# Weight lows of q, k and v on VectorE, banks of their products in the bank table, logits summed on TensorE

## The chip, the cores and the metric

One Trainium2 chip. The kernel runs on all 8 cores, each with two of the 16 sequences and all of the weights; no core talks to another. The metric is the device time in microseconds of the slowest core, and the median over the runs is taken.

## What is computed

`x` is (16, 1024, 256) float32. Two layers, each with a residual and a layer norm:

```python
# 1. a gated recurrence (RG-LRU)
u = x @ Wi.T + bi
g = sigmoid(x @ Wg.T + bg)
h[t] = g[t] * h[t-1] + (1 - g[t]) * u[t]
x = layernorm(x + h @ Wo.T + bo)
# 2. attention whose projections are a mixture of 8 experts
logits = normalized(x) @ normalized(sim_matrix) - sigmoid(gates)
mask = logits > 0                    # a token without an expert takes its best two
weights = softmax(relu(logits) where mask)
q = einsum('tc,ecd,te->td', x, q_proj, mask)     # the same for k and v, D = 128
attn_out = softmax(causal(q k^T / sqrt(128))) v
final = einsum('td,edc,te->tc', attn_out, o_proj, mask * weights)
x = layernorm(x + final)
```

## The kernel before

**Precision.** Products are made of a high part and a low part of each operand (`split`: high x high, low x high, high x low). So every operand has a high, made by ScalarE as a rounded copy, and a low, which is the operand minus its high. For the expert weights of q, k and v the parts are float16 in `wqkv`, scaled by 256 (`UP`), and each matrix is made in two halves of 4 experts (128 x 1024). `w_high n part` makes a high, `w_low n part` a low. Of the six lows of q, k, v (n = 0, 1, 2; part = 0, 1), VectorE makes only the first, `w_low 0 0` (L926). GpSimd makes the other five (`POOL_LOWS`, L1255). [...]

**Tiles and stages.** The tokens of a core run through in five chunks: chunks 0 and 1 have 256 tokens, chunks 2, 3 and 4 have 512. For each chunk the mixer (gate, inp, scan, x1_sum), layer norm (`ln`, `ln_apply`), transposition (`x1_turn`), `logits`, `route_mask`, `mask_turn`, eight masked copies of the turned x1 (`mask c e`) and the products `qkv c e o` (expert e, o = q, k, v) follow each other. The products of a chunk are the long work of TensorE; scores, softmax, P V and the output projection of earlier tokens run between them.

**Order.** It is written out by hand in `STEPS`, one list for all engines. Each engine walks the list and takes the steps of which it has a part; within an engine nothing overtakes. Around the change the list reads (chunk 0's products; the steps behind a bar follow that product):

```python
x1_turn 0 0 | x_bias 1 | x1_turn 0 1 | inp 2 0 | h_split 1 1 | w_high 1 0 | logits 0 | gate 2 1 | route_mask 0 | w_low 1 0 |
x1_sum 1 0 | tanh 2 1 | scan_in 2 0 | mask_turn 0 | x_bias 2 | ...
qkv 0 0 1 | scan 2 0 | scan 2 1 | x1_turn 1 0 | x1_turn 1 1
qkv 0 2 1 | h_split 2 1 | norm_root 1 | w_low 2 0 | w_low 0 1
qkv 0 3 1 | w_high 1 1 | logits 1
qkv 0 1 2 | route_mask 1 | w_high 2 1
qkv 0 2 2 | w_low 1 1 | x_load 3
qkv 0 4 0 | w_high 3 0 | x1_sum 2 0 | mask 0 5 | w_low 2 1 | mask 0 6 | mask 0 7 | mask_turn 1 | x_split 3 0 | ...
```

`qkv 0 e o` waits for the low of its half; all products of q and k of experts 0 to 3 stand ahead of those of v. The masks 0 4 to 0 7 write over the raw weights of q and k and wait for the low that reads them last.

**Lines.** L537 is every product of TensorE, L589 the transposes of x1, L605 the logits, L611 the transposition of the mask, L1000 `ln_apply`, L1006 the low of the turned x1, L1041 to L1068 `route_mask` (L1041 the reduction that is removed), L1076 the cast in `mask_turn`, L1118 the masked copies, L1261 `x_bias` on GpSimd (x plus the output bias), L1268 the start of `ln` on GpSimd. The PSUM banks of most steps are handed over by a table (`bank_use`, `count_banks`), which counts who filled and who freed a bank. The products `qkv` are not in it and wait by hand.

## Time and profile before

| | us |
|---|---|
| median of 3 runs | 294.72 |
| the runs | 294.18, 294.72, 296.13 |
| span of the profiled execution, slowest core | 293.0 |
| spans of its cores | 286.5 to 293.0 |

| engine, slowest core | busy us | share | instructions |
|---|---|---|---|
| TensorE, matmuls | 265.1 | 90% | 1562 |
| VectorE | 223.1 | 76% | 487 |
| ScalarE | 110.4 | 38% | 227 |
| GpSimd | 90.9 | 31% | 115 |

The profile is one execution, and its span is that of the slowest core from the first to the last instruction. An instruction counts as busy from when it starts on its engine until it ends, also where it stands still inside. The granted clock is 1.00 when TensorE runs at 2.4 GHz and 0.50 at 1.2 GHz. Matmuls overlap, so that the durations of single ones don't add up; a group of them is read from its start to its end. In the chain of waits each piece is the time for which the end of the kernel depended on that work.

### The profile page before, as it was taken

What the parts mean: (1) busy time and instruction counts of PE and PEld (TensorE: products, weight loads), DVE (VectorE), ACT (ScalarE), POOL (GpSimd) and SP (SyncE); (2) the same over time, 40 slices, a digit from 0 to 9 for tenths busy, and PEclk for the clock granted to TensorE, in tenths of its full rate; (3) what the DMA queues carried; (4) which work ended last, traced back from release to release, by engine and by line L of the source; (5) the groups of instructions that cost most, each with busy time, mean ns of one, the idle gap of its engine ahead of it and who ended that gap; (6) DMA issues with size and microseconds to landing.
All of it is one profiled execution on the core that took longest, in us unless ns stands there. A gap on an engine that the chain in (4) does not pass through costs nothing.

```text
span 293.0 us, 4505 instructions; the slowest of 8 cores (286.5 to 293.0 us)
## 1 busy us (share of the span) xinstructions
PE 265.1 (90%) x1562; PEld 180.6 (62%) x1562; DVE 223.1 (76%) x487; ACT 110.4 (38%) x227; POOL 90.9 (31%) x115
## 2 busy tenths in 40 slices
PE   6693868779999999999999999999999999998990
PEld 1692646648888755576675665546665565666880
DVE  3288999987995989867978759477896447767785
ACT  3544644800314244143424241313442334345550
POOL 4366727503400070022410130002331233331475
PEclk9579768959999999999999999999999999999996
DMA  5679910202002500031000000120000000012201
GB/s 113 199 204 287 293 37 0 75 20 55 0 1 34 184 1 2 0 105 42 1 2 0 0 2 0 48 99 0 1 0 2 0 0 2 20 51 75 73 20 54
DMA packets 12886, 15.41 MB, mean 53 GB/s; under 512 B 1472, under 2 KB 9024, under 8 KB 12864
## 3 DMA queue, kind: packets, MB, share of 16 engines
q1 hardware_dynamic: 12864, 15.12, 17.5%
q8 instruction: 13, 0.21, 0.3%
q14 instruction: 9, 0.07, 0.1%
HBM read 12.99 MB, written 2.13 MB: 52 GB/s over the span
## 4 chain that ended last, share of the span: by engine, by line
PE 72%; DVE 17%; issue 2%; POOL 1%; ACT 0%; POOLq 0%; DVEq 0%
PE banks L537 66%; DVE x L1000 3%; PE banks L673 3%; DVE xm L1118 2%; DVE x L1180 1%; PE banks L589 1%; DVE hbuf L960 1%; DVE rt L1047 1%; DVE vbuf L1051 1%; DVE vbuf L1052 1%; PE banks L621 1%; DVE rt L1045 1%; DVE negmax L1138 1%; DVE st L982 1%; PE banks L605 1%
## 5 line engine op out<-in xcount | busy, mean ns | idle before, releaser
L537 PE MATMUL banks<-xm,wqkv 128*128 128x512 f16 (+1 forms) x720 | 138.0, 343 | 0.3 <-DVE xm L1118 0.3
L537 PEld LDWEIGHTS banks<-xm,wqkv 128*128 128x128 f16 x720 | 69.2, 100 | 52.2 <-issue 6.8
L1288 POOL TENSOR_TENSOR side<-side,tmp 128x256 f32<-128x256 f32 x48 | 38.0, 792 | 124.0 <-ACT tmp L867 121.2
L537 PE MATMUL banks<-wo_e,a 128*128 128x512 f32 x192 | 55.1, 421 | 0.0
L537 PEld LDWEIGHTS banks<-wo_e,a 128*128 128x128 f32 x192 | 35.4, 189 | 9.1
L1118 DVE TENSOR_TENSOR xm<-x1t,mk 128x2048 f16<-128x2048 f16 (+1 forms) x40 | 39.6, 1018 | 0.1
L1180 DVE SCALAR_TENSOR_TENSOR x<-banks,cw,x 128x256 f32<-128x256 f32 x64 | 30.8, 482 | 11.2 <-PE banks L537 8.4
L537 PE MATMUL banks<-xh,wr 128*128 128x512 f32 (+1 forms) x80 | 26.8, 426 | 3.8 <-DVE xl L933 2.4
L867 ACT ACTIVATE tmp<-banks,cw 128x256 f32<-128x256 f32 x48 | 20.6, 471 | 13.0 <-issue 12.6
L835 ACT ACTIVATE pt<-banks 128x512 f16<-128x512 f32 (+3 forms) x24 | 11.8, 490 | 33.7 <-PE banks L673 33.7
L1145 DVE TENSOR_TENSOR pt<-banks,pt 128x512 f16<-128x512 f32 (+3 forms) x24 | 13.3, 554 | 10.9 <-ACT pt L835 10.4
L537 PEld LDWEIGHTS banks<-xh,wr 128*128 128x128 f32 x80 | 17.0, 243 | 6.6 <-issue 3.8
L867 ACT ACTIVATE side<-banks,cw 128x256 f32<-128x256 f32 x16 | 7.6, 476 | 29.1 <-PE banks L537 17.3
L1268 POOL TENSOR_TENSOR vp<-mv,epsilons 128x4 f32<-128x4 f32 (+1 forms) x5 | 2.6, 517 | 50.7 <-DVE mv L993 50.7
L537 PE MATMUL banks<-qk 128*128 128x512 f32 (+3 forms) x72 | 16.6, 361 | 0.0
L761 ACT ACTIVATE gbuf<-banks,bias_gh 128x512 f32<-128x512 f32 (+1 forms) x10 | 6.0, 596 | 27.9 <-PE banks L537 27.9
L537 PE MATMUL banks<-xl,wr 128*128 128x512 f32 (+1 forms) x40 | 16.4, 410 | 0.0
L1138 DVE TENSOR_REDUCE negmax<-banks 128x1 f32<-128x128 f32 (+7 forms) x16 | 12.0, 748 | 3.1 <-PE banks L666 2.9
L537 PE MATMUL banks<-pt,v 128*128 128x128 f16 (+3 forms) x126 | 12.9, 257 | 1.1 <-DVE v L1132 1.1
L825 ACT ACTIVATE p<-banks,negmax 128x128 f32<-128x128 f32 (+7 forms) x16 | 11.8, 739 | 4.9 <-DVE negmax L1138 4.8
L537 PEld LDWEIGHTS banks<-qk 128*128 128x128 f32 x72 | 12.3, 189 | 2.2
L537 PEld LDWEIGHTS banks<-pt,v 128*128 128x128 f16 x126 | 8.9, 98 | 5.8 <-DVE v L1132 1.4
(142 smaller groups left out, 360.5 us busy)
## 6 DMA issues: line engine op xcount, KB each, us to landing
mk<-mask_rows SPq DMA_DIRECT2D x12, 256.0 KB, 3.7
x<-x SPq DMA_DIRECT2D x4, 512.0 KB, 10.1
y<-x SPq DMA_DIRECT2D x3, 512.0 KB, 2.9
pt<-o_proj SPq DMA_DIRECT2D x1, 1024.0 KB, 10.1
hbuf<-xt SPq DMA_DIRECT2D x4, 256.0 KB, 3.8
p<-w_mixer SPq DMA_DIRECT2D x3, 256.0 KB, 6.2
xm<-xt SPq DMA_DIRECT2D x4, 128.0 KB, 5.1
xm<-xt SPq DMA_DIRECT2D x2, 256.0 KB, 9.2
```

Of the source, the lines that this page charges most:

```text
L537: r = pe.matmul(dst, lhsT=w, rhs=m, start=first and n == 0, stop=last and n == len(pairs) - 1)
L673: r = pe.transpose(bank_of("p_turn", b, j, part)[:, n * P:(n + 1) * P], p32[:, j % 2, kt * P:(kt + 1) * P], ident[:, :])
L761: act.activation(gbuf[:, m, tok], bank_of("gate", c, m)[:, 0:tok.stop - tok.start], ACT.Tanh, bias=bias_gh[:, m:m + 1], scale=0.5).then_in ...
L825: act.activation(p32[:, j % 2, 0:w], bank_of("score", b, j)[:, 0:w], ACT.Exp, bias=negmax[:, g:g + 1], accum_out=psums[:, g:g + 1]).then_i ...
L835: act.activation(pt[:, 0, UT * part:UT * part + n, (j % UT) * P:(j % UT + 1) * P], bank_of("p_turn", b, j, part)[:, 0:n * P].rearrange("p ...
L867: act.activation(dst, bank_of("o_proj", b, j, part)[:, i * C:(i + 1) * C], ACT.Copy, scale=cw[:, j, 2 * part + i:2 * part + i + 1]).then_i ...
L1000: dve.tensor_scalar(x1[:, g, :], x1[:, g, :], mv[:, g, 0:1], rs[:, g:g + 1], ALU.subtract, ALU.mult).then_inc(sem("x1_ready"), 1)
L1118: dve.tensor_tensor(xm[:, e, :, tok], x1t[:, u % X1T_RING, :, tok], mk[:, e // 2, e % 2, tok].unsqueeze(1).to_broadcast([P, 2 * KC, tok.st ...
L1138: dve.reduce_max(negmax[:, g:g + 1], bank_of("score", b, j)[:, 0:w], AX.X, negate=True).then_inc(sem("max_found"), 1)
L1145: dve.tensor_tensor(dst[:, 1], bank_of("p_turn", b, j, part)[:, 0:n * P].rearrange("p (n q) -> p n q", n=n), dst[:, 0], ALU.subtract).then ...
L1180: dve.scalar_tensor_tensor(x1[:, NT * b + j, :], bank_of("o_proj", b, j, part)[:, i * C:(i + 1) * C], cw[:, j, 2 * part + i:2 * part + i + ...
L1288: pool.tensor_tensor(side[:, j % 2, :], side[:, j % 2, :], tmp[:, n % TMP_RING, :], ALU.add).then_inc(sem("side_added"), 1)
```

## The change

The five lows that GpSimd made are made by VectorE, at the same places in the list, in the form that `w_low 0 0` has; ScalarE's scaled copies go. All six lows count on one semaphore. `logits` sums the three products of high and low in PSUM (6 passes of 8 columns for a tile of 128 tokens, in place of 4 passes of 16 or 8 columns), and `route_mask` loses its first reduction: the multiplication by `rnorm` reads PSUM. The products `qkv` of the first expert stand in the bank table. Two steps of `p_turn` on ScalarE and on VectorE wait for the lows whose raw weights they write over. The diff, cut to its core:

```diff
 POOL_SPLITS = (1, 2)
-POOL_LOWS = (1, 2, 3, 4, 5)
...
         bank = 7
+    elif name == "qkv" and args[1] == 0 and CHUNKS[args[0]][1] == 0:
...
+        bank, signal = args[2], "vt_ready" if args[2] == 2 else "qk_split"
...
         ahead[step] = need
-        filled = f"full{banks[0]}"
-        count[filled] = count.get(filled, 0) + 1
-        full[step] = (filled, count[filled])
+        if step[0] != "qkv":
+            filled = f"full{banks[0]}"
+            count[filled] = count.get(filled, 0) + 1
+            full[step] = (filled, count[filled])
...
         def low_made(n, part):
-            at = 3 * part + n
-            if at in POOL_LOWS:
-                return "w_lows_by_gpsimd", POOL_LOWS.index(at) + 1
-            return "w_lows_by_vector", sum(d not in POOL_LOWS for d in range(at + 1))
+            return "w_lows", 3 * part + n + 1
...
                 for j in range(t.stop - t.start):
-                    dst = bank_of("logits", c)[:, j * 2 * E:(j + 1) * 2 * E]
...
-                    for n, (s, k) in enumerate(((0, 0), (0, 1), (1, 0), (1, 1))):
-                        w = 2 * E if s == 0 else E
-                        r = pe.matmul(dst[:, 0:w], lhsT=x1t[:, u % X1T_RING, s * KC + k, at], rhs=sn[:, k, 0:w], start=n == 0, stop=n == 3)
+                    pairs = [p for k in range(KC) for p in split(
+                        lambda s: x1t[:, u % X1T_RING, s * KC + k, at], lambda s: sn[:, k, s * E:(s + 1) * E])]
+                    r = passes(bank_of("logits", c)[:, j * E:(j + 1) * E], pairs)
...
                     wait(pe, *low_made(o, e // UT))
-                if c == 0 and e == 0:
...
-                    bank_read(pe, *(("gate", 2, 0), ("gate", 2, 1), ("spread", 3))[o])
...
-                    if o < 2:
-                        wait(pe, "qk_split", 2 * (u - 1) + o + 1)
-                    else:
-                        wait(pe, "vt_ready", u)
+                    bank_ready(pe, ("qkv", c, e, o))
...
                 act.wait_ge(sem(f"qkv_loaded{n}"), 16)
-                r = act.activation(wqkv[:, 0, n, :, :, :].rearrange("p e k d -> p (e k d)")[:, half], raw[n][:, half], ACT.Copy, scale=UP)
-                if 3 * part + n in POOL_LOWS:
...
-                    r = act.activation(raw[n][:, half], raw[n][:, half], ACT.Copy, scale=UP)
-                r.then_inc(sem("qkv_high"), 1)
+                act.activation(wqkv[:, 0, n, :, :, :].rearrange("p e k d -> p (e k d)")[:, half], raw[n][:, half],
+                               ACT.Copy, scale=UP).then_inc(sem("qkv_high"), 1)
...
                     bank_full(act, "pv", u - 1)
+                if b == 0 and (j, part) in ((0, 0), (UT, 1)):
+                    wait(act, "o_split", part + 1)
+                    wait(act, *low_made(2, part))
...
                     return
-                if 3 * part + n in POOL_LOWS:
-                    return
...
-                dve.scalar_tensor_tensor(low, raw[n][:, half], UP, high, ALU.mult, ALU.subtract).then_inc(sem(low_made(n, part)[0]), 1)
+                dve.scalar_tensor_tensor(low, raw[n][:, half], UP, high, ALU.mult, ALU.subtract).then_inc(sem("w_lows"), 1)
...
                 dve.reciprocal(rnorm[:, 2, 0:n], rnorm[:, 1, 0:n]).then_inc(sem("norm_step"), 1)
-            MASK_STEPS, SOFT_STEPS = 9, 4
+            MASK_STEPS, SOFT_STEPS = 8, 4
...
             def route_mask(c):
-                n, per_tile, quad, (logit, fb, rank, scaled, _), (top, idle, *_), maskb = router(c)
+                n, per_tile, quad, (logit, fb, rank, *_), (top, idle, *_), maskb = router(c)
...
-                dve.reduce_sum(scaled, bank_of("logits", c)[:, 0:n * 2 * E].rearrange("p (t s e) -> p t e s", t=n, s=2),
-                               AX.X).then_inc(free_signal("logits", c), 1)
+                wait(dve, "norm_step", 3 * c + 3)
+                dve.tensor_tensor(logit, bank_of("logits", c)[:, 0:n * E].rearrange("p (t e) -> p t e", t=n),
+                                  rnorm[:, 2, 0:n].unsqueeze(2).to_broadcast(per_tile), ALU.mult).then_inc(free_signal("logits", c), 1)
...
-                wait(dve, "norm_step", 3 * c + 3)
-                dve.tensor_tensor(logit, scaled, rnorm[:, 2, 0:n].unsqueeze(2).to_broadcast(per_tile), ALU.mult).then_inc(sem("mask_step"), 1)
+                dve.tensor_tensor(logit, logit, gate_sb[:, 2, :].unsqueeze(1).to_broadcast(per_tile), ALU.subtract).then_inc(sem("mask_step"), 1)
...
-                dve.tensor_tensor(logit, logit, gate_sb[:, 2, :].unsqueeze(1).to_broadcast(per_tile), ALU.subtract).then_inc(sem("mask_step"), 1)
-                after(c, 2)
...
-                after(c, 3)
+                after(c, 2)
...
+                after(c, 4)
...
+                dve.tensor_scalar(idle, top, 0.0, None, ALU.is_le).then_inc(sem("mask_step"), 1)
...
-                dve.tensor_scalar(idle, top, 0.0, None, ALU.is_le).then_inc(sem("mask_step"), 1)
-                after(c, 6)
...
-                after(c, 8)
+                after(c, 7)
...
-                after(c, 9)
+                after(c, 8)
...
                 wait(dve, "pth_ready", 12 * b + k)
+                if b == 0 and (j, part) in ((0, 0), (UT, 1)):
+                    wait(dve, "o_split", part + 1)
+                    wait(dve, *low_made(2, part))
...
                                    ALU.subtract).then_inc(sem(xl_made(c)[0]), 1)
-            def w_low(n, part):
-                if n == 3 or 3 * part + n not in POOL_LOWS:
-                    return
-                half = slice(part * 1024, (part + 1) * 1024)
-                pool.wait_ge(sem("qkv_high"), 3 * part + n + 1)
-                high, low = (wqkv[:, s, n, :, :, :].rearrange("p e k d -> p (e k d)")[:, half] for s in range(2))
-                pool.tensor_tensor(low, raw[n][:, half], high, ALU.subtract).then_inc(sem(low_made(n, part)[0]), 1)
...
                 pool.tensor_tensor(rs2[:, at], vp2[:, at], roots[:, E:E + n], ALU.pow).then_inc(sem("fin_rstd"), n)
-            walk(pool, {"w_prep": w_prep, "w_low": w_low, "sim_sum": sim_sum, "x_split": x_split, "x_bias": x_bias, "ln": ln, "norm_root": norm_root, "o_proj": o_proj_part, "fin": fin})
+            walk(pool, {"w_prep": w_prep, "sim_sum": sim_sum, "x_split": x_split, "x_bias": x_bias, "ln": ln, "norm_root": norm_root, "o_proj": o_proj_part, "fin": fin})
```

## Rows read from the trace of the kernel before

**Rows 1.** Spans and mean granted clocks of cores 1 and 3.
```profile
core 1: 287.9 us, clock 0.971
...
core 3: 293.0 us, clock 0.946
```

**Rows 2.** Busy time by stage, core 3; columns in the first line.
```profile
core 3: us, PE busy (x) PEld busy (x) DVE busy (x) ACT busy (x) POOL busy (x), PEclk, DMA share, GB/s
...
60.00:75.00 15.00, 14.35 (x91) 11.41 (x92) 11.77 (x32) 2.02 (x3) 4.40 (x5) 0.78 0.14 37
```

**Rows 3.** Chain of waits, core 3: start, us, engine, tile and line.
```profile
45.31 4.13 DVE x L1000 x2
49.45 2.37 DVE hbuf L960 x2
...
54.67 2.12 DVE vbuf L1051
56.80 2.15 DVE vbuf L1052
...
82.75 0.38 PE banks L605 x16
```

**Rows 4.** Timeline of GpSimd, core 3: start, us, line, tiles, idle time before.
```profile
34.55 2.37 POOL L1261 TENSOR_TENSOR x<-x,bias_o 128x1024 f32<-128x1024 f32 x1
...
45.03 2.13 POOL L1255 TENSOR_TENSOR wqkv<-pt,wqkv 128x1024 f16<-128x1024 f32 x1
...
56.60 2.18 POOL L1255 TENSOR_TENSOR wqkv<-pt,wqkv 128x1024 f16<-128x1024 f32 x1
70.44 0.56 POOL L1268 TENSOR_TENSOR vp<-mv,epsilons 128x4 f32<-128x4 f32 x1 [11.66 <-DVE mv L993]
```

**Rows 5.** Timeline of VectorE, core 3.
```profile
26.01 1.19 DVE L926 SCALAR_TENSOR_TENSOR wqkv<-xm,wqkv 128x1024 f16<-128x1024 f32 x1
28.08 0.74 DVE L1000 TENSOR_SCALAR x<-x,mv,rs 128x256 f32<-128x256 f32 x2 [0.88 <-POOL rs L1270]
...
32.99 1.63 DVE L1045 TENSOR_TENSOR rt<-rt,rnorm 128x16 f32<-128x16 f32 x1
34.65 2.29 DVE L1047 TENSOR_TENSOR rt<-rt,gate_sb 128x16 f32<-128x16 f32 x1
...
51.74 0.72 DVE L1006 TENSOR_TENSOR x1t<-banks,x1t 128x256 f16<-128x256 f32 x2
...
54.26 0.17 DVE L1045 TENSOR_TENSOR rt<-rt,rnorm 128x16 f32<-128x16 f32 x1
```

**Rows 6.** Timeline of TensorE, core 3.
```profile
44.20 4.33 PE L537 MATMUL banks<-xm,wqkv 128*128 128x256 f16 x30
...
52.76 3.43 PE L537 MATMUL banks<-xm,wqkv 128*128 128x256 f16 x30
...
60.36 0.29 PE L611 MATMUL banks<-identb,maskb 128*128 128x128 bf16 x1 [2.74 <-DVE maskb L1068]
60.94 5.30 PE L537 MATMUL banks<-xm,wqkv 128*128 128x256 f16 x24 [0.29 <-DVE xm L1118]
...
76.74 0.33 PE L589 MATMUL banks<-ident,x 128*128 128x128 f32 x1 [0.59 <-DVE x L1000]
```

**Rows 7.** Timeline of TensorE, core 1.
```profile
50.11 0.34 PE L605 MATMUL banks<-sn,x1t 128*128 128x16 f16 x8 [2.42 <-DVE x1t L1006]
50.31 3.44 PE L537 MATMUL banks<-xm,wqkv 128*128 128x256 f16 x30
...
58.48 2.79 PE L537 MATMUL banks<-xm,wqkv 128*128 128x256 f16 x24 [0.35 <-DVE xm L1118]
...
71.66 0.33 PE L589 MATMUL banks<-ident,x 128*128 128x128 f32 x1 [0.58 <-DVE x L1000]
```

**Rows 8.** Timeline of SyncE's DMA issues, core 3: the second load of x.
```profile
22.46 3.87 SPq L480 DMA_DIRECT2D x<-x  x1
```

**Rows 9.** DMA issues by tile: count, KB each, median us to landing.
```profile
x<-x SPq DMA_DIRECT2D x4, 512.0 KB, 10.1
...
mk<-mask_rows SPq DMA_DIRECT2D x4, 128.0 KB, 3.2
```

## The prediction

> **What bounds the kernel now.** I read the spans of the cores first [rows 1]. All cores do the same work, yet core 3 takes 293.0 us and core 1 only 287.9 us. The slower one has the lower granted clock. The busy time by stage of core 3 says where: from 60 to 75 us TensorE is busy 14.35 of 15 us, but the clock granted to it is only 0.78 [rows 2]. The chain of waits shows what lies ahead of that [rows 3]. Between 45 and 59 us it runs over VectorE, and three of its pieces are far too long for what they are. Two `ln_apply` instructions take 4.13 us, and two comparisons of 128x128 take 2.12 and 2.15 us.
>
> The timelines of GpSimd and VectorE explain the long pieces [rows 4, 5]. GpSimd makes five weight lows, two of which are shown, with 2.13 and 2.18 us. While one runs, a VectorE instruction with two SBUF operands, or an `ln_apply`, stands still until it ends. L1045 takes 1.63 us at 32.99 and 0.17 us at 54.26. Two L1000 take 0.74 us at 28.08, when no low runs, and 4.13 us of the chain from 45.31, under two lows. L1051 at 54.67 and L1052 at 56.80 are held by the last two. So a "busy" VectorE is here largely a waiting one.
>
> The Trainium skill, page SBUF — State Buffer, section "Who interferes with whom", says that GpSimd and VectorE share one pair of SBUF ports, that one of them holds it for a whole instruction, and that a VectorE instruction with two SBUF inputs needs it against a GpSimd one that reads SBUF. By that rule the trace agrees: L1052 ends at 58.95, the low under it at 58.78.
>
> The last view is TensorE's own timeline on cores 3 and 1 [rows 6, 7]. Both wait about 2.75 us for `route_mask` of chunk 1 (ahead of L611). On core 3 the next 24 matmuls take 5.30 us, on core 1 2.79 us: behind that wait one ran at 1.2 GHz, the other at 2.4. From there both march alike. From the end of the 24 (66.24 and 61.27) to the marked transpose of x1 of chunk 2 (L589 at 76.74 and 71.66) are 10.5 and 10.4 us, and from that transpose to the end of the span 216.3 and 216.2 us. So the time is decided ahead of it, and the rest is a constant unless the change adds to it.
>
> **The change, part by part, in core 3's times.** Five GpSimd lows go. With the free durations of what they held up (0.17, 2 x 0.33 and 2 x 0.2 us), 1.45 (L1045), 3.45 (L1000) and 3.85 us (L1051, L1052) of stillness go with them, 8.75 us in all. ScalarE loses five copies, behind which nothing on the chain waited. VectorE gains five lows of 1.19 us, the price of the one it makes already (L926 [rows 5]).
>
> Stage A, up to the cast of the first mask. `x_bias` of chunk 2 no longer has a low ahead of it on GpSimd, but it needs the second load of x, issued at 22.46 [rows 8]. Such loads land 10.1 us after issue in the median [rows 9]: 32.6. Its 2.37 us [rows 4] end at 35.0, so L1047 ends at 35.2 and not at 36.94: 1.7 us gained. If x landed earlier, another two-operand instruction would stand still, to about the same sum. Then `w_low 1 0` stands between `route_mask 0` and the cast: 1.2 us lost. Gain of the stage 0.45 us. The fused first step of `route_mask` saves a reduction of about 0.2 us, but L1047 waits for GpSimd anyway; the four more passes of `logits 0` lie under the same wait. Without that cover they would cancel each other.
>
> Stage B, the products of chunk 0. TensorE starts them 0.45 us earlier, at 43.75, and the first 30 matmuls take 4.33 [rows 6]: 48.1. `ln_apply 1` now needs 0.7 and not 4.13 us, so it ends at 45.5 and both scans (2.37 [rows 3]) at 47.9. The transposes of x1 start at 48.1. They and 18 matmuls (at 24 in 2.79, 2.1 us) bring TensorE to 50.45, and it has done logits at 50.8. VectorE gets the turned x1 at 48.75. From the first L1006 to L1045 it took 2.5 us (51.74 to 54.26 [rows 5]). I allow 0.4 us more, as ScalarE's copies of x1 and h now come in one row, and take off the reduction: 51.45. Here stand `w_low 2 0` and `w_low 0 1`, which end at 52.6 and 53.75. The products of v need the first; GpSimd had made it by 47.16 [rows 4]. So a new wait of TensorE appears, 50.8 to 52.6, 1.8 us, and behind it are queued all later products.
>
> Then 30 matmuls and `x1_sum 2 0` take 4.85 us as before (52.76 to 57.62, where the 2.74 us wait ahead of 60.36 begins [rows 6]): 57.45. On VectorE `route_mask 1` took 6.05 us from L1045 to the mask's transposition (54.26 to 60.3); without the two stills it is 2.2. The mask is there at 55.95, so that the wait of 2.74 us is gone. `w_low 1 1` ends at 57.1, `mask 0 5` (0.6 us) at 57.7, `w_low 2 1` at 58.85, `mask 0 6` at 59.45. TensorE waits 0.25 us for the first mask and about 1.1 us for the second. Its 24 matmuls end at 61.5 if the clock is full, where they ended at 66.24. That is 4.75 us gained: about 2.5 of them clock (5.30 less 2.79), 2.25 wait.
>
> Stage C. The cast of the second mask comes near 60.1. The store and the loads of the mask rows follow; a load takes 3.2 us to land [rows 9]. They are there at about 65, just when `mask 1 0` is due, 4 us behind the 24 matmuls. So the 10.4 us hold: the marked transpose comes at 61.5 + 10.4 = 71.9, not at 76.74.
>
> Behind it `logits` takes 24 passes a chunk in place of 16, in three chunks. Sixteen take 0.38 us of the chain [rows 3], so eight cost 0.19 and three chunks 0.6 us, in full, as TensorE is the bound there. If the halved width of some of them paid, it would be 0; if the added ones cost twice as much, 1.2. I take 0.6, the row's own rate. The three saved reductions and the new waits in `p_turn` (what they wait for lies far ahead in VectorE's own queue) are hidden under TensorE. The table of bank owners asks for the same releases of banks 0 to 2 as the waits written out did: nothing.
>
> Sum: -4.8 + 0.6 = -4.2 us; span 71.9 + 216.3 + 0.6 = 288.8. The profiled execution's span of 293.0 lies 1.7 under the median of 294.72. Forecast: 290.5 us.
>
> A sentence of the same page speaks against the change: VectorE's own low has two SBUF inputs, so by the rule it takes the pair from GpSimd for 1.19 us. GpSimd stands idle for 11.66 us ahead of 70.44 [rows 4], where the four late lows fall; by that the sum is unchanged.
>
> **Rivals.** *The clock falls in the new wait.* TensorE stops 1.8 us, and 0.25 and 1.1 us soon after. For: a stop of 2.74 us left it at 1.2 GHz on core 3. Against: core 1 stood 2.42 us ahead of its logits at 50.11, and the 30 matmuls behind took 3.44 us, the full rate. Price: a half-speed stretch like the old one, 2.5 us. Time 293.0, no change.
>
> *There is no clock to win.* If the slowest core of the measured runs is one whose clock, like core 1's, did not fall behind the old wait, 4.2 - 2.5 = 1.7 us are left: 293.0. Against: the slowest core is slow partly because its clock fell [rows 1].
>
> *Slower: VectorE still stands still.* If what holds L1000 and L1051 were not the lows, the chain would keep its long pieces and carry 4 x 1.2 = 4.8 us of moved lows and 0.6 of logits: 300. Or the moved lows stand still themselves: it turns slower where one costs VectorE over about 2.2 us instead of 1.19. For: L1047 took 2.29 us under an `x_bias` [rows 5], which stays on GpSimd. Against: none is due where the late lows run, and every long piece has a low beside it.
>
> *A greater gain.* The half-speed stretch of the first products (30 matmuls in 4.33, against 3.44 on core 1) shrinks too, and the narrow passes are cheap: 288.9 to 289.6.
>
> **How the numbers follow.** The forecast has 0.64, the clock that falls 0.14, no clock to win 0.11, slower 0.06, the greater gain 0.05. About 1%, 2.9 us, is what a measurement of this kernel can tell from no change. Forecast and greater gain lie beyond it, both cases of 293.0 within it: faster 0.69, same 0.25, slower 0.06. The range goes from the greater gain, 289.0, to those two cases at 293.0.
>
> **What would show it.** In the new profile no L1000 or L1051 lasts over 0.5 us ahead of 62 us. The low appears on VectorE six times, near 1.2 us. TensorE waits about 1.8 us for the low of v, its 2.7 us wait for the mask is gone, and the 24 matmuls take 2.8 us. From the marked transpose to the end are 216.9 us. I am wrong if the clock between 50 and 62 us falls to 0.5, if a moved low lasts over 2 us, or if the constant is none.

## The result, and the profile after

| | before | after |
|---|---|---|
| median, us | 294.68 (294.18 to 296.13, 4 runs) | 291.26 (290.65 to 292.7, 4 runs) |
| ratio, 95% interval | | 0.989 (0.985 to 0.993) |
| span of the profiled execution, slowest core | 293.0 (core 3) | 291.0 (core 0) |
| mean of the eight spans | 289.4 | 287.0 |

The changed kernel is 3.4 us faster, 1.1%; forecast were 290.5 us, 4.2 us faster, in a range of 289.0 to 293.0. The eight spans gained 2.4 us in the mean. The profiled execution is the longest of the four (292.7 us). The page of the profile gives the first view: VectorE has 221.2 us busy in place of 223.1, although it took over five lows. The stillness that went (8.75 us by the forecast) outweighs the five new lows. In the costliest groups two waits are new, with the values of the slowest core.

```profile
PE 264.6 (91%) x1594; PEld 180.8 (62%) x1594; DVE 221.2 (76%) x487; ACT 105.3 (36%) x222; POOL 79.7 (27%) x110
...
L537 PE MATMUL banks<-xm,wqkv 128*128 128x512 f16 (+1 forms) x720 | 137.4, 343 | 1.7 <-DVE wqkv L916 1.7
...
L1106 DVE TENSOR_TENSOR xm<-x1t,mk 128x2048 f16<-128x2048 f16 (+1 forms) x40 | 39.8, 1023 | 1.0 <-DMA mk<-mask_rows 1.0
```

VectorE's timeline after, core 0 (start, us, engine, line, operation, tiles). It answers to [rows 5] and the long pieces of [rows 3], which are of another core: compare durations and distances, not the clock times alone. In the changed kernel L916 is a low, L990 `ln_apply`, L1039 and L1040 the two comparisons, L1064 the cast, L1106 the masked copies and L1244 `x_bias`.

```profile
33.76 2.48 DVE L1040 TENSOR_TENSOR vbuf<-rt 128x128 f32<-128x128 f32 x1
...
37.50 1.22 DVE L916 SCALAR_TENSOR_TENSOR wqkv<-xm,wqkv 128x1024 f16<-128x1024 f32 x1
...
39.30 0.20 DVE L1064 CAST maskt<-banks 32x128 f16<-32x128 bf16 x1
...
45.08 0.73 DVE L990 TENSOR_SCALAR x<-x,mv,rs 128x256 f32<-128x256 f32 x2
...
51.76 1.21 DVE L916 SCALAR_TENSOR_TENSOR wqkv<-pt,wqkv 128x1024 f16<-128x1024 f32 x1
52.88 1.22 DVE L916 SCALAR_TENSOR_TENSOR wqkv<-xm,wqkv 128x1024 f16<-128x1024 f32 x1
...
54.43 0.29 DVE L1039 TENSOR_TENSOR vbuf<-rt 128x128 f32<-128x128 f32 x1
54.64 0.28 DVE L1040 TENSOR_TENSOR vbuf<-rt 128x128 f32<-128x128 f32 x1
```

The two `ln_apply` take 0.73 us, not 4.13, the two comparisons 0.29 and 0.28, not 2.12 and 2.15. The moved lows take 1.20 to 1.22 us, with one exception among the 40 of the eight cores, shown below.

Stills are left under `x_bias`, the instruction of GpSimd that stayed. The one of chunk 2 (2.54 us from 33.55) holds the comparison at 33.76 for 2.48 us. The forecast left the place of this still open and fixed its sum. On core 6 it fell on a moved low: `w_low 1 0` starts 0.04 us behind `x_bias` and takes 3.40 us. The transposed mask waits for it there; core 6 was not among the slowest (286.0 us). The `x_bias` of the next chunk holds the four `ln_apply` of chunk 2, core 0: 3.42 us, where two free ones take 0.73. It did so before as well (3.42 us from 73.27 on core 3), and it ends just ahead of the marked transpose, which waits 0.58 us for it. Neither forecast nor change touched this still; what moving `x_bias` would give was not measured.

VectorE and GpSimd after, core 6, and then core 0:

```profile
31.88 3.40 DVE L916 SCALAR_TENSOR_TENSOR wqkv<-xm,wqkv 128x1024 f16<-128x1024 f32 x1
...
31.84 2.35 POOL L1244 TENSOR_TENSOR x<-x,bias_o 128x1024 f32<-128x1024 f32 x1 [4.58 <-DMA x<-x]
```

```profile
69.14 3.42 DVE L990 TENSOR_SCALAR x<-x,mv,rs 128x256 f32<-128x256 f32 x4
...
70.06 2.35 POOL L1244 TENSOR_TENSOR x<-x,bias_o 128x1024 f32<-128x1024 f32 x1
```

TensorE after, core 0 and then core 1; they answer to [rows 6] and [rows 7].

```profile
44.10 4.51 PE L537 MATMUL banks<-xm,wqkv 128*128 128x256 f16 x30
...
53.02 5.12 PE L537 MATMUL banks<-xm,wqkv 128*128 128x256 f16 x30 [1.73 <-DVE wqkv L916]
...
59.46 2.78 PE L537 MATMUL banks<-xm,wqkv 128*128 128x256 f16 x24
...
72.62 0.33 PE L589 MATMUL banks<-ident,x 128*128 128x128 f32 x1 [0.58 <-DVE x L990]
```

```profile
51.26 3.45 PE L537 MATMUL banks<-xm,wqkv 128*128 128x256 f16 x30 [1.73 <-DVE wqkv L916]
...
58.03 2.14 PE L537 MATMUL banks<-xm,wqkv 128*128 128x256 f16 x18 [0.91 <-DVE xm L1106]
...
70.51 0.33 PE L589 MATMUL banks<-ident,x 128*128 128x128 f32 x1 [0.59 <-DVE x L990]
```

The wait of 2.75 us for `route_mask` is gone on all cores. The new wait for the low of v is there, 1.73 us (2.31 on cores 5 and 7), and its clock has fallen on cores 0 and 7: 30 matmuls in 5.12 us instead of 3.45. The marked transpose comes at 72.62, forecast 71.9. From the cast of the first mask to it the eight cores took 34.4 to 37.5 us before and 31.5 to 33.3 after, 3.8 us less in the mean.

What remains of the miss lies behind that transpose. From it to the end were 216.17 to 216.43 us on all eight cores before; 216.9 were forecast; after, they are 217.61 to 217.69 on six cores and 218.38 and 218.37 on cores 0 and 2. Three places account for it.

*Logits.* Each of the three chunks behind the marked transpose costs 0.20 us more (0.75 us for 24 passes, 0.55 for 16). That is the 0.6 of the forecast.

*The rows of the mask.* Only on cores 0 and 2, VectorE's timeline has a wait for the DMA that brings `mk` for the first masked copy of chunk 2, 0.96 and 0.97 us. There core 0 falls 0.75 us behind core 3; 0.7 of it are left at the end.

```profile
93.59 1.23 DVE L1106 TENSOR_TENSOR xm<-x1t,mk 128x2048 f16<-128x2048 f16 x1 [0.96 <-DMA mk<-mask_rows]
```

*The last 15 us.* On all cores 15.1 to 15.4 us passed before from the last transposes of `p_turn` to the end, after 16.0. There ScalarE copies the transposes of `p_turn` into `pt` (L835, after it L827) and scales products of the output projection into `tmp` and `side` (L867, after it L859). ScalarE's timeline of core 1 before, then after:

```profile
271.93 1.44 ACT L867 ACTIVATE tmp<-banks,cw 128x256 f32<-128x256 f32 x3
273.40 0.60 ACT L835 ACTIVATE pt<-banks 128x512 f16<-128x512 f32 x1
```

```profile
271.38 1.20 ACT L859 ACTIVATE tmp<-banks,cw 128x256 f32<-128x256 f32 x3
273.12 0.60 ACT L827 ACTIVATE pt<-banks 128x512 f16<-128x512 f32 x1 [0.55 <-PE banks L665]
```

The transposes that this copy waits for start at 272.71 before and 272.15 after. The copy follows 0.69 us behind them before and 0.97 us after. A pause of nearly this size is there before too, but among the three scalings (1.44 us instead of 1.20), where nobody waited. VectorE's and GpSimd's timelines show what the 0.28 us do, before and then after, core 1:

```profile
275.67 0.43 DVE L1188 TENSOR_TENSOR x<-x,side 128x256 f32<-128x256 f32 x1
...
279.79 0.42 DVE L1188 TENSOR_TENSOR x<-x,side 128x256 f32<-128x256 f32 x1
...
275.73 2.90 POOL L1288 TENSOR_TENSOR side<-side,tmp 128x256 f32<-128x256 f32 x3
279.93 2.62 POOL L1288 TENSOR_TENSOR side<-side,tmp 128x256 f32<-128x256 f32 x3 [1.30 <-ACT tmp L867]
```

```profile
275.39 0.78 DVE L1179 TENSOR_TENSOR x<-x,side 128x256 f32<-128x256 f32 x1
...
279.50 0.96 DVE L1179 TENSOR_TENSOR x<-x,side 128x256 f32<-128x256 f32 x1
...
275.17 2.65 POOL L1271 TENSOR_TENSOR side<-side,tmp 128x256 f32<-128x256 f32 x3
279.44 2.48 POOL L1271 TENSOR_TENSOR side<-side,tmp 128x256 f32<-128x256 f32 x3 [1.63 <-ACT tmp L859]
```

Before, VectorE's sum of `x` and `side` starts 0.06 and 0.14 us ahead of GpSimd's instructions and takes 0.42. After, GpSimd's start first, by 0.22 and 0.06 us, and the sum takes 0.78 and 0.96. The second loses 0.54 us on the path to the end, with the 0.28 us that makes 0.8. The Trainium skill, page SBUF — State Buffer, section "Who interferes with whom", says: "Issue order, not op shape, decides who blocks." By that rule the trace agrees: 0.06 us of order turn 0.42 us into 0.96.

The chain of waits after, core 1, has these pieces in it: "issue" where nothing is waited for, then the two long sums.

```profile
272.80 0.32 issue
273.12 0.61 ACT pt L827
...
275.39 0.80 DVE x L1179
...
279.50 0.97 DVE x L1179
```

### The profile page after: what moved, and what is told of

It reads as the page before. It is cut to its first block, busy times and chain, and to the rows that moved or that the text cites. A ratio compares the mean times of both kernels' runs of the same rounds, so it can differ in the third digit from the quotient of the medians.

```text
span 291.0 us, 4563 instructions; the slowest of 8 cores (282.2 to 291.0 us)
## 1 busy us (share of the span) xinstructions
PE 264.6 (91%) x1594; PEld 180.8 (62%) x1594; DVE 221.2 (76%) x487; ACT 105.3 (36%) x222; POOL 79.7 (27%) x110
## 3 DMA queue, kind: packets, MB, share of 16 engines
q1 hardware_dynamic: 12864, 15.12, 18.5%
HBM read 12.99 MB, written 2.13 MB: 52 GB/s over the span
## 4 chain that ended last, share of the span: by engine, by line
PE 74%; DVE 13%; issue 3%; ACT 1%; POOL 1%; POOLq 0%; DVEq 0%; ACTq 0%
PE banks L537 68%; PE banks L665 3%; DVE xm L1106 2%; DVE x L990 2%; DVE x L1171 2%; PE banks L589 1%; DVE vbuf L1040 1%; DVE x L1179 1%; PE banks L620 1%; DVE negmax L1126 1%; DVE wqkv L916 1%; DVE st L972 1%; PE banks L644 0%; DVE st L1181 0%; DVE x L969 0%
## 5 line engine op out<-in xcount | busy, mean ns | idle before, releaser
L1106 DVE TENSOR_TENSOR xm<-x1t,mk 128x2048 f16<-128x2048 f16 (+1 forms) x40 | 39.8, 1023 | 1.0 <-DMA mk<-mask_rows 1.0
L859 ACT ACTIVATE tmp<-banks,cw 128x256 f32<-128x256 f32 x48 | 20.4, 471 | 12.9 <-issue 12.6
L827 ACT ACTIVATE pt<-banks 128x512 f16<-128x512 f32 (+3 forms) x24 | 11.8, 490 | 35.2 <-PE banks L665 35.2
L859 ACT ACTIVATE side<-banks,cw 128x256 f32<-128x256 f32 x16 | 7.6, 475 | 28.9 <-PE banks L537 17.1
L665 PE MATMUL banks<-ident,p 128*128 128x128 f32 x72 | 11.9, 274 | 1.2 <-DVE pt L1136 1.2
```

The lines of the kernel that those rows point to most:

```text
L665: r = pe.transpose(bank_of("p_turn", b, j, part)[:, n * P:(n + 1) * P], p32[:, j % 2, kt * P:(kt + 1) * P], ident[:, :])
L827: act.activation(pt[:, 0, UT * part:UT * part + n, (j % UT) * P:(j % UT + 1) * P], bank_of("p_turn", b, j, part)[:, 0:n * P].rearrange("p ...
L859: act.activation(dst, bank_of("o_proj", b, j, part)[:, i * C:(i + 1) * C], ACT.Copy, scale=cw[:, j, 2 * part + i:2 * part + i + 1]).then_i ...
L1106: dve.tensor_tensor(xm[:, e, :, tok], x1t[:, u % X1T_RING, :, tok], mk[:, e // 2, e % 2, tok].unsqueeze(1).to_broadcast([P, 2 * KC, tok.st ...
```

## The experiments

Eleven kernels ran. Ratios are to the kernel before on the same chip. "Rest" is the time from the marked transpose to the end, "tail" that from the last transposes of `p_turn` to the end, both without the cores that wait for mask rows.

| kernel | median us | ratio, 95% | rest | tail |
|---|---|---|---|---|
| before | 294.68 | | 216.2 | 15.2 |
| changed kernel | 291.26 | 0.989 (0.985 to 0.993) | 217.6 | 16.0 |
| only the lows moved | 290.78 | 0.987 (0.982 to 0.992) | 216.2 | 15.2 |
| only the logits | 294.67 | 1.001 (0.999 to 1.003) | 216.8 | 15.2 |
| only table and waits | 294.74 | 1.001 (0.998 to 1.003) | 216.2 | 15.2 |
| changed, ScalarE's copies kept | 290.84 | 0.989 (0.984 to 0.994) | 216.8 | 15.2 |
| changed, 1 idle wait | 290.01 | 0.984 (0.981 to 0.987) | 216.8 | 15.2 |
| changed, 2 idle waits | 289.63 | 0.985 (0.983 to 0.987) | 216.8 | 15.2 |
| changed, 4 idle waits | 290.4 (one run) | | 216.8 | 15.2 |
| lows moved, 4 idle waits | 290.85 | 0.986 (0.981 to 0.991) | 217.0 | 16.0 |
| lows, v's low early | 289.7 | 0.986 (0.983 to 0.988) | 216.3 | 15.2 |
| lows, new order | 289.08 | 0.983 (0.980 to 0.985) | 216.2 | 15.2 |
| before, GpSimd's lows in quarters | 293.51 (one run) | | 216.2 | 15.2 |

Single cores have a tail of 15.9 in four of these kernels: one each of the changed kernel with ScalarE's copies kept, with 1 and with 4 idle waits, and of the lows in quarters. In three groups of runs the kernel before had medians of 294.39, 294.24 and 294.91 us, so small differences are read from the ratios.

### The parts alone

```diff
-POOL_LOWS = (1, 2, 3, 4, 5)
+POOL_LOWS = ()
```

> The kernel before with the weight lows alone moved to VectorE; logits, bank table and the waits in p_turn stay as before. Theory A (the lows are the gain, the logits cost 0.2 us a chunk on TensorE from chunk 2 on, and the last 0.8 us of loss behind the marked transpose belong to ScalarE's instruction stream): the stills of L1000 and L1051 are gone, TensorE waits about 1.7 us for the low of v, and from the marked transpose of x1 of chunk 2 to the end it is 216.3 us, or 217.1 if ScalarE's pause near the end falls on the chain here too. Time 290.0 to 290.7. Rival B (the gain comes from the shorter route_mask of the new logits): 293 or more. Rival C (the loss in the tail belongs to the logits): 216.3 us for the last part, for certain.

290.78 us, 0.1 above its forecast. All of the gain is here. The rest stays 216.2 us and ScalarE's copy starts 0.70 us behind its transposes. The wait for the low of v is 1.83 us, 2.41 on some cores, and behind it the clock fell on five cores. TensorE of core 1, and then core 0, where it did not fall:

```profile
53.37 5.12 PE L537 MATMUL banks<-xm,wqkv 128*128 128x256 f16 x30 [1.82 <-DVE wqkv L926]
...
59.81 2.78 PE L537 MATMUL banks<-xm,wqkv 128*128 128x256 f16 x24
```

```profile
51.79 3.45 PE L537 MATMUL banks<-xm,wqkv 128*128 128x256 f16 x30 [1.83 <-DVE wqkv L926]
...
58.78 2.14 PE L537 MATMUL banks<-xm,wqkv 128*128 128x256 f16 x18 [0.91 <-DVE xm L1118]
```

The fall costs 5.12 - 3.45 = 1.67 us, but from the start of the 30 to the end of the 24 matmuls it is 9.22 us against 9.13. Whoever is slow no longer waits for the masks.

The second is the form of logits and of `route_mask` on the kernel before.

```diff
-                        r = pe.matmul(dst[:, 0:w], lhsT=x1t[...], rhs=sn[:, k, 0:w], start=n == 0, stop=n == 3)
+                    r = passes(bank_of("logits", c)[:, j * E:(j + 1) * E], pairs)
...
-                dve.reduce_sum(scaled, ...)
```

> The kernel before with the new logits alone (6 passes a tile, no reduction in route_mask). Theory A: nothing gained ahead of the marked transpose, as the later instructions stand still under GpSimd's lows anyway; 0.2 us lost in each of three chunks behind it: 216.9 us from there to the end, ScalarE's tail as before. Time 295.0 to 295.4. Rival B: over 2 us faster than before. Rival C: 217.7 us for the last part and 296.

294.67 us against 294.39 in the same runs, below the 295.0 to 295.4 that were forecast; the rest grows by 0.6 us (216.78 to 216.92 on the five cores that don't wait for mask rows). On the path it costs the 0.6 that were forecast, and the median can't tell it from nothing.

The third has the bank table for `qkv` and the two waits in each `p_turn` step, nothing else.

```diff
+    elif name == "qkv" and args[1] == 0 and CHUNKS[args[0]][1] == 0:
...
+                if b == 0 and (j, part) in ((0, 0), (UT, 1)):
+                    wait(act, "o_split", part + 1)
+                    wait(act, *low_made(2, part))
```

> The kernel before with the banks of q, k, v in the table and the new waits in p_turn, nothing else. Theory A: no wait of TensorE changes, 294.7 within 0.3 us; the last part is 216.3 us, unless the four waits more on ScalarE move its pause onto the chain (then 217.1 and up to 0.8 us slower). Rival D (the new waits themselves hold somebody up): an idle time on ScalarE or VectorE ahead of the first p_turn of each half, 0.5 us or more slower.

294.74 us, rest 216.15 to 216.3 on five cores, tail 15.1 to 15.3 on all. It costs nothing. So none of the three parts has the 0.8 us of the tail alone.

### What makes the tail longer

Before, ScalarE made a second copy for each of GpSimd's lows, the raw weights scaled in place, and GpSimd subtracted the high from it. The first kernel here is the changed one with these five copies put back, so that VectorE subtracts as GpSimd did.

```diff
+                if 3 * part + n:
+                    r = act.activation(raw[n][:, half], raw[n][:, half], ACT.Copy, scale=UP)
...
+                if 3 * part + n:
+                    dve.tensor_tensor(low, raw[n][:, half], high, ALU.subtract).then_inc(sem("w_lows"), 1)
```

> The changed kernel, but ScalarE goes on making the five scaled copies, and VectorE subtracts from them: five instructions more on ScalarE, each low the same length. Theory A: the stretch up to the marked transpose as in the changed kernel within 0.3 us, since nothing waited for the copies; in the tail ScalarE's pause of some 0.27 us lies at another instruction, and where that one is off the chain the last part is 216.9 and not 217.7 us: 290.5. Rival E (the tail is longer because all work arrives at another time): 217.7 us as in the changed kernel, 291.3.

290.84 us; the tail is 15.2 us again on seven cores, and the short sums of 0.43 us are back. The ratio, 0.989, is that of the changed kernel: the traces show the 0.8 us, the medians don't. So copies far ahead, which nobody waits for, decide about the last 15 us. Two theories stood: that the number of instructions ahead of the tail matters, or that the copies change something in the data's timing. Then idle waits in place of copies: they wait for a semaphore that has its value already.

```diff
         def _(act):
+            for _ in range(2):
+                act.wait_ge(sem("consts"), 1)
```

> The changed kernel with two more waits at the head of ScalarE's program, on a semaphore that is long satisfied; no work is added. Theory A (the tail's loss comes from a pause of about 0.27 us that sits at a fixed place of ScalarE's instruction stream, and the change moved it onto the chain): the pause falls on an earlier instruction, ScalarE starts the copy of the last p_turn 0.69 and not 0.97 us behind its transposes, VectorE's additions of the side sums last 0.43 us again instead of 0.79 and 0.96, and from the last p_turn to the end it is 15.2 us and not 16.0. Time 290.4. Rival E (the tail is longer for another reason that comes with the change): 16.0 us and 291.2.

289.63 us. All eight cores have a tail of 15.13 to 15.21. The forecast was 290.4. By the ratios two waits that do nothing gain 0.4%, 1.2 us (0.983 to 0.987 against 0.985 to 0.993, which overlap a little); 0.8 us are traced.

A count then says more than a repair: before to "only the lows" ScalarE loses five copies and the tail stays good, the changed kernel adds the four waits of `p_turn` to that and the tail goes bad. So four idle waits should spoil the good one, and a single one mend the changed kernel.

```diff
-POOL_LOWS = (1, 2, 3, 4, 5)
+POOL_LOWS = ()
...
+            for _ in range(4):
+                act.wait_ge(sem("consts"), 1)
```

> The kernel with the moved lows alone, and four waits at the head of ScalarE's work that are already satisfied there. Theory A (a short pause of ScalarE at a fixed place of its instruction stream; what stands at that place decides): the changed kernel has five copies fewer than before and four waits more, and these four idle waits bring the lows alone to the same count. So the loss of the tail appears in a kernel whose tail was good: last p_turn transposes to end 16.0 us instead of 15.2, ScalarE's copy 0.97 instead of 0.70 us behind the transposes, adds of 0.78 and 0.96 us; marked transpose to end 217.0 instead of 216.2, median near 291.5. Theory B (the new waits of p_turn or the new form of logits cost it): nothing changes, 216.2 and 15.2 us, 290.8.

The tail is 15.95 to 16.1 us on all eight cores, the rest 217.0 on six. The median missed: 290.85, forecast 291.5, and its ratio of 0.986 is no worse than the 0.987 of the kernel with the good tail. So the loss stands in the traces alone; the medians of four runs each are too coarse for it. ScalarE's and VectorE's timelines, core 1, where the transposes start at 272.88:

```profile
273.85 0.60 ACT L838 ACTIVATE pt<-banks 128x512 f16<-128x512 f32 x1 [0.55 <-PE banks L673]
```

```profile
276.12 0.78 DVE L1191 TENSOR_TENSOR x<-x,side 128x256 f32<-128x256 f32 x1
...
280.23 0.96 DVE L1191 TENSOR_TENSOR x<-x,side 128x256 f32<-128x256 f32 x1
```

273.85 - 272.88 = 0.97 us, and sums of 0.78 and 0.96: the changed kernel's numbers, without its logits, its table or its waits.

The same head on the changed kernel, once with one wait, once with four:

```diff
+            for _ in range(1):
+                act.wait_ge(sem("consts"), 1)
```

> The changed kernel with one satisfied wait at the head of ScalarE's work. Theory A: its stream is then as long as the one of the kernel before (five copies fewer, five waits more), so the pause falls back under the third scaling: tail 15.2 us, marked transpose to end 216.8 us, median near 289.7 as with two such waits. Theory B (what two waits did was luck of the start or a matter of the waits in p_turn): tail 16.0 and 217.6 us, as in the changed kernel.

The copy follows 0.69 to 0.70 us behind, the tail is 15.12 to 15.23 on seven cores, the median 290.01. Core 7 has 15.9: its second sum starts at 7.28 us instead of 7.08 behind the transposes and takes 0.96, with the copy in time. So that race can be lost for other reasons on a single core. The expected place missed: the pause does not fall back under the scalings, which take 1.20 us on all eight cores and not 1.44, although the stream has as many instructions as before.

```diff
+            for _ in range(4):
+                act.wait_ge(sem("consts"), 1)
```

> The changed kernel with four satisfied waits. Theory A: the pause moves further ahead in the tail, under scalings that nobody waits for: tail 15.2 us, 216.8 us from the marked transpose to the end. If instead it falls on another copy of p_turn that VectorE waits for, the tail takes 15.5 to 16.0. Theory B: 16.0.

290.4 us in one run, tail 15.2 to 15.3 on seven cores, again 15.9 on core 7.

The traces of all kernels together show the pause at three places. It lies among the scalings ahead of the last copy (1.44 to 1.46 us) in the kernel before, in the one with only the logits and in the one with the lows in quarters. It lies at the copy (0.97 us behind the transposes) in the changed kernel and in the lows with four idle waits. It lies at the next scaling behind the copy in the three kernels that have five copies fewer and no new wait: their `side` scaling starts 2.36 us behind the transposes, elsewhere 2.08. In the other five kernels none shows in these last microseconds. This fits a pause that stays at its place in the stream while the work moves past it, a shorter stream putting it later. A plain count of instructions, a copy as much as a wait, does not give the place, as the single idle wait shows. What the pause is, the records don't show.

### Whether the order of the lows was right

Where the low of v comes last, TensorE stands. With the lows on VectorE, `w_low 2 0` is put right behind the scans:

```diff
-qkv 0 0 1 | scan 2 0 | scan 2 1 | x1_turn 1 0 | x1_turn 1 1
+qkv 0 0 1 | scan 2 0 | scan 2 1 | w_low 2 0 | x1_turn 1 0 | x1_turn 1 1
```

> Lows on VectorE and old logits as in e1_lows, but w_low 2 0 stands behind scan 2 1, where VectorE waits for TensorE's transposes anyway, instead of behind norm_root 1. Theory A (TensorE's new wait of 1.7 to 1.8 us costs what VectorE's chain is late): the wait for the low of v is gone, on no core does the clock fall in the 30 matmuls behind it (3.45 us on all eight, where the changed kernel showed 5.12 on two), VectorE wins about 1 us on the cores whose first products ran at half clock and nothing on the others: 289.6 to 290.2. Rival F (the wait was hidden behind the mask's wait that follows): 290.8 as e1_lows.

289.7 us; the interval, 0.983 to 0.988, overlaps that of the lows alone, so a gain over them is not shown. The wait for v is gone on all cores and the 30 matmuls take 3.43 to 3.44 us everywhere. In its place TensorE waits 1.54 to 1.60 us for the turned x1 on three cores, then 1.17 to 1.49 for mask 0 5. On cores 4, 6 and 7 the clock fell there instead, as on core 4:

```profile
52.27 0.83 PE L537 MATMUL banks<-xm,wqkv 128*128 128x256 f16 x6 [1.49 <-DVE xm L1118]
54.01 3.71 PE L537 MATMUL banks<-xm,wqkv 128*128 128x256 f16 x18 [0.91 <-DVE xm L1118]
```

So the other lows that stand ahead of masks were moved too, each to where VectorE has time: `w_low 1 0` behind the first two masks, `w_low 1 1` behind `mask 0 6`, `w_low 2 1` behind `x1_add 2 0`.

```diff
-route_mask 0 | w_low 1 0 |
+route_mask 0 |
...
-mask 0 0 | mask 0 1 |
+mask 0 0 | mask 0 1 | w_low 1 0 |
...
-mask 0 5 | w_low 2 1 | mask 0 6 |
+mask 0 5 | mask 0 6 | w_low 1 1 |
...
-qkv 0 7 0 | x1_add 2 0
+qkv 0 7 0 | x1_add 2 0 | w_low 2 1
```

> As e6_early, and three more lows leave VectorE's chain: w_low 1 0 stands behind the first two masks instead of ahead of the first mask's cast, w_low 1 1 behind mask 0 6, w_low 2 1 behind x1_add 2 0. Theory A (each moved low of 1.2 us that stood on the chain to the masks is won, up to TensorE's own work): the first mask's cast comes 1.2 us earlier, TensorE's wait of 0.9 us for mask 0 6 is gone, the second mask's cast comes 2 to 3 us earlier. 287.8 to 288.8. Rival G (TensorE is the bound already from the first products on): not below 289.5.

289.08 us (288.23 to 290.67), the best kernel here: 5.2 us under the one before (294.24 in the same runs), and its interval, 0.980 to 0.985, lies below that of the changed kernel, 0.985 to 0.993. It missed its forecast of 287.8 to 288.8 by 0.3. In the mean over the cores the cast of the first mask comes 1.2 us earlier than in the kernel above it, as forecast (between the kernel before and that with the bank table alone, which have the same steps there, such means differ by 0.9). The cast of the second comes 1.1 earlier, not 2 to 3, and the wait of 0.9 us for mask 0 6 became one of 1.05. From the first cast to the marked transpose it takes 32.3 us, no less than the 32.1 above it. So the gain over it, as far as there is one, comes from the low moved from ahead of the first cast. TensorE still waits 0.35 and 1.05 us for masks and 1.1 to 1.7 us for the turned x1 on six cores, but nowhere did the clock fall behind it. TensorE, core 4:

```profile
54.84 1.48 PE L537 MATMUL banks<-xm,wqkv 128*128 128x256 f16 x12 [0.35 <-DVE xm L1118]
57.37 1.49 PE L537 MATMUL banks<-xm,wqkv 128*128 128x256 f16 x12 [1.05 <-DVE xm L1118]
```

### Whether a still lasts as long as GpSimd's instruction

On the kernel before, each of GpSimd's lows in four instructions of 256 columns:

```diff
-                pool.tensor_tensor(low, raw[n][:, half], high, ALU.subtract).then_inc(sem(low_made(n, part)[0]), 1)
+                ready = raw[n][:, half]
+                for q in range(4):
+                    at = slice(q * 256, (q + 1) * 256)
+                    r = pool.tensor_tensor(low[:, at], ready[:, at], high[:, at], ALU.subtract)
+                r.then_inc(sem(low_made(n, part)[0]), 1)
```

> The kernel before, with each of GpSimd's five lows made in four pieces of 256 columns. Theory A (a VectorE instruction with two SBUF operands stands still for as long as one GpSimd instruction lasts, not for a share of the bandwidth): L1045, L1047, L1051 and L1052 stand still for no more than about 0.6 us each, but as the pieces follow each other the next VectorE instruction can be caught again; the two L1000 together last less than the 4.26 us of before. Rival H (the two share bandwidth, or VectorE stands still for the whole of GpSimd's work): the same durations as before, 2.1 to 2.2 us for L1051 and for L1052.

293.51 us in one run. VectorE's and GpSimd's timelines, core 3:

```profile
43.50 1.11 DVE L1000 TENSOR_SCALAR x<-x,mv,rs 128x256 f32<-128x256 f32 x2
...
52.98 0.72 DVE L1051 TENSOR_TENSOR vbuf<-rt 128x128 f32<-128x128 f32 x1
53.62 0.75 DVE L1052 TENSOR_TENSOR vbuf<-rt 128x128 f32<-128x128 f32 x1
```

```profile
43.80 4.44 POOL L1258 TENSOR_TENSOR wqkv<-pt,wqkv 128x256 f16<-128x256 f32 x4
```

The stills shrink with GpSimd's instruction, from 2.12 and 2.15 to 0.72 and 0.75 us. That is against a shared bandwidth, which would have left them as long as before. But now the two alternate: GpSimd's low takes 2.6 to 4.4 us instead of 2.13 on core 3, and far more of VectorE's instructions are held a little. Cutting up the work is no substitute for moving it.

## Why the prediction came out so

Right, with its number beside it:

- *What the stills were.* Lows on GpSimd. The lows alone give the whole gain, and in quarters they hold VectorE a third as long.
- *Stage A.* The cast was forecast at 38.95 and came at 39.30 on core 0. Its gain of 0.45 us can't be read from this: over the cores the cast came at 34.2 to 39.4 us before and at 33.1 to 39.3 after.
- *Stage B.* A wait of 1.8 us for the low of v, measured 1.73. `w_low 2 0` to end at 52.6, it ended at 52.97. A second wait of 1.1 us for `mask 0 6`, 0.91 where the clock held. The small first one, 0.25, did not come in the changed kernel.
- *Stage C.* 10.4 us from the end of the 24 matmuls to the marked transpose: 10.38 (core 0) and 10.34 (core 1). From the cast of the first mask to the marked transpose 32.95 us were forecast; it took 33.3 and, on core 1, 32.9. These 10.4 us hold the still of chunk 2's `ln_apply`, which the forecast carried over without naming it.
- *Logits.* 0.6 us, 0.20 in each of three chunks. *Bank table.* Nothing.

**The step that failed** is "the rest is a constant unless the change adds to it", with logits as the only thing added. It should have been 216.3 + 0.6 + 0.8. The term that is missing is the tail: the change takes five instructions from ScalarE and gives it four waits, and a pause of ScalarE of 0.28 us comes to lie at a copy that VectorE waits for, which turns the order of two instructions. The forecast called the copies' removal free, as nothing on the chain waited behind them, and the waits hidden; both are true at their places and not at the end. With one or two idle waits, which take this term away on seven and on eight cores, the changed kernel has 290.01 and 289.63 us, within 0.9 us below the forecast. The medians don't prove the term, though: with ScalarE's copies kept it goes and the ratio stays 0.989, and with the lows and four idle waits it comes and the ratio stays 0.986. It is shown by the traces.

**The rival "the clock falls in the new wait"** came true on two of eight cores, the slowest among them, but at a wrong price. In the forecast a half-speed stretch cost 2.5 us; 30 matmuls lose 1.67, and of that most is given back, as the masks are then ready. Core 0 needed 9.22 us from the start of the 30 to the end of the 24 matmuls, core 1 8.91, as forecast (52.6 to 61.5): 0.3 us net. The 30 matmuls began 0.4 us late (53.02), mostly from stage A. The two make the 0.7 us by which core 0's marked transpose is late. "VectorE still stands" is refuted for the long pieces: 4.13 us of `ln_apply` are 0.73. But its sign that a moved low lasts over 2 us came on core 6 (3.40 us), and on core 4 of the kernel with one idle wait (3.43). The reason given against it, that no `x_bias` is due where the late lows run, leaves out the early `w_low 1 0`, which is the one that was held. "No clock to win" has no support: it gave 293.0, the measured interval ends at 0.993 or 292.7 us, and the 24 matmuls run at the full rate (2.78 us) on the slowest core.

**Not foreseen:** the wait for mask rows on cores 0 and 2. In the profile of before no core has it at this place. In those of all twelve other kernels one to four cores have it, 0.18 to 2.05 us. Three of these leave the lows on GpSimd: the logits alone (three cores, 0.83 to 2.05 us), the bank table alone (three, 0.26 to 0.63) and the lows in quarters (two, 0.22 and 0.67). So the moved lows don't bring it. One profile of the kernel before is too few to say that it never has it. It accounts for 0.7 us of the slowest profiled span. Why the rows come late on some cores is open; no run was made for it. The forecast's span of 288.8 against 291.0 on core 0 is then 0.7 (up to the transpose), 0.8 (tail) and 0.7 (rows). The median came closer, 0.8 us above its forecast, as the profiled execution was the longest of the four: so far the number was also luck.

## What to carry to other kernels

A VectorE instruction that is much longer than its shape, with one of GpSimd's under it to its end, is a wait. Look at GpSimd's instructions that stay, too: here `x_bias` still holds `ln_apply`, and on one core it held a moved low. Price the move by the free durations, then follow the order of the engine that receives the work: here another order of the lows has a ratio of 0.983 against 0.987, which is likely but not shown to be a gain (intervals 0.980 to 0.985 and 0.982 to 0.992). And don't call the last stretch of a kernel a constant where VectorE and GpSimd race for order by a tenth of a microsecond; look at the margin between their starts, for the removal of instructions elsewhere can turn it.

## What the runs showed of the hardware

- ScalarE pauses for about 0.28 us near the end, at a place that moves when instructions far ahead are taken away or added: among three scalings (1.44 instead of 1.20 us), at the last copy (0.97 instead of 0.69) or at the scaling behind it (2.36 instead of 2.08). Where it is at the copy, the tail is 16.0 us on all cores; elsewhere 15.2, but for single cores with 15.9.
- A VectorE low that starts 0.04 us behind an `x_bias` of GpSimd takes 3.40 us instead of 1.22.
- Behind a stop of TensorE of 1.7 to 1.8 us at the low of v the clock was down on 11 of 42 cores, in the seven kernels that have the wait for v's low; behind one of 2.3 to 2.4 us on 12 of 14. Before, a stop of 2.4 us left it up on core 1 [rows 7]. The length of the stop alone doesn't tell it.
- A low of 128x1024 takes 1.2 us on VectorE, where it scales and subtracts, and 2.1 on GpSimd, which only subtracts.
- The four transfers of mask rows of chunk 2 (256 KB each) that land in 4.8 us in the median on core 3 of the changed kernel take 6.2 on core 0 in the same execution, and VectorE waits for them there.
